# Router slots computed one iteration later, and their rows scattered there

### Which function is being tuned?

```python
    x = x + 0.5 * _L0_ffn_ref(_layernorm(x, axis=-1), L0_ffn_router_w, L0_ffn_w1, L0_ffn_w3, L0_ffn_w2)
    x = x + _L0_attn_ref(_layernorm(x, axis=-1), ...)
    x = x + 0.5 * _L0_ffn_ref(_layernorm(x, axis=-1), L0_ffn_router_w, L0_ffn_w1, L0_ffn_w3, L0_ffn_w2)
    x = x + 0.5 * _L1_ffn_ref(_layernorm(x, axis=-1), L1_ffn_Wg, L1_ffn_bg, L1_ffn_W1, L1_ffn_b1, ...)
    x = x + _L1_attn_ref(_layernorm(x, axis=-1), ...)
    x = x + 0.5 * _L1_ffn_ref(_layernorm(x, axis=-1), L1_ffn_Wg, L1_ffn_bg, L1_ffn_W1, L1_ffn_b1, ...)
# _L0_ffn_ref, routing (8 experts, 2 per token)
        logits = x @ router_w
        top_vals, top_idx = jax.lax.top_k(logits, K)
        importance = jax.nn.softmax(top_vals.astype(jnp.float32), axis=-1).astype(x.dtype)
```

### Which lines change?

In `routers(f)`, `router_slots` of a sequence moves from the middle of iteration s+1 to the head of iteration s+2 on VectorE, and GpSimd's `scatter` of it moves to iteration s+2 as well, still behind `router_rstd`. The order within the attention stages, the order on TensorE and on ScalarE, and all buffers stay.

```diff
@@ GpSimd
                 for i in range(-1, SEQS + 2):
                     if valid(i + 1):
                         router_rstd(f, i + 1)
-                    if valid(i - 1):
-                        scatter(f, i - 1, 0, range(NT))
-                        scatter(f, i - 1, 1, range(NT))
+                    if valid(i - 2):
+                        scatter(f, i - 2, 0, range(NT))
+                        scatter(f, i - 2, 1, range(NT))
                     if f == 0 and i == 0:
                         rest()
@@ VectorE
             def routers(f):
                 for i in range(-1, SEQS + 2):
+                    if valid(i - 2):
+                        router_slots(f, i - 2, 4 + (i - 2) % 2)
                     if valid(i + 1):
                         n = i + 1
                         if f:
@@
                         router_top(f, i - 1, 2 + (i - 1) % 2)
                         router_places(f, i - 1)
                         router_diff(f, i - 1)
-                        router_slots(f, i - 1, 4 + (i - 1) % 2)
                     if valid(i):
                         router_norm(f, i)
                     if valid(i - 1):
```

### Where does the old version spend its time?

The page is one execution under the profiler, slowest core; times in us unless marked ns, Lnnn a source line. Parts: engine busy times, 40 slices in busy tenths (PEclk is TensorE's granted clock), DMA queues, the critical chain, the costliest instruction groups (busy, mean ns, idle before and its releaser), DMA issues.

```text
span 3251.2 us, 74232 instructions
## 1 busy us (share of the span) xinstructions
PE 2452.9 (75%) x24646; PEld 1587.5 (49%) x24646; DVE 2142.8 (66%) x6077; ACT 1627.3 (50%) x3371; POOL 1503.6 (46%) x1644
## 2 busy tenths in 40 slices
PE   1229949888999857732289849999999999958881
PEld 1217737666667646622278713333333333327770
DVE  3537657566666545556567758888888888836665
ACT  0116625444444435521167617766766667646660
POOL 4760043555553356657700074556656652135551
PEclk9999969889989989965599959999999999979996
DMA  8123322222222133222232221111111111012225
GB/s 159 45 59 103 104 74 73 59 67 68 69 67 59 30 95 107 84 85 89 64 90 87 71 62 31 53 38 45 51 37 47 50 36 41 20 45 68 74 72 166
DMA packets 250054, 222.84 MB, mean 69 GB/s; under 512 B 67079, under 2 KB 230669, under 8 KB 249165
## 3 DMA queue, kind: packets, MB, share of 16 engines
q1 hardware_dynamic: 216028, 148.82, 16.7%
q0 software_dynamic: 33664, 69.27, 7.1%
HBM read 114.00 MB, written 107.53 MB: 68 GB/s over the span
## 4 chain that ended last, share of the span: by engine, by line
PE 56%; DVE 11%; issue 10%; ACT 7%; another core or an unknown queue 6%; DMA 4%; SPq 3%; POOL 2%; ACTq 1%; POOLq 0%; DVEq 0%
PE PS L525 10%; PE PS L529 9%; PE PS L705 7%; PE PS L674 5%; PE PS L616 5%; PE PS L653 5%; ACT arena L853 3%; ACT arena L910 2%; PE PS L657 2%; DVE xr L1267 2%; PE PS L723 2%; DVE mxs L1492 2%; PE PS L661 2%; PE PS L551 2%
## 5 line engine op out<-in xcount | busy, mean ns | idle before, releaser
L963 ACT ACTIVATE arena<-PS 128x512 f32<-128x512 f32 (+1 forms) x1344 | 700.7, 586 | 336.2 <-PE PS L674 168.6
L1106 POOL DMA_INDIRECT slot_inputs<-xs,slots x512 | 510.3, 997 | 493.2 <-PE PS L674 218.1
L1492 DVE TENSOR_REDUCE mxs<-PS 128x1 f32<-128x512 f32 x1024 | 651.4, 684 | 127.9 <-PE PS L653 119.6
L1172 POOL DMA_INDIRECT G<-block_outputs,places x256 | 253.5, 990 | 711.6 <-DMA block_outputs<-arena 429.0
L653 PE MATMUL PS<-w,q 96*128 96x512 f16 x1024 | 395.2, 387 | 34.2 <-DVE mxs L1492 32.3
L1115 POOL DMA_INDIRECT choice_outputs<-arena x284 | 300.1, 1057 | 233.3 <-DVE arena L1431 64.6
L674 PE MATMUL PS<-q,w 100*128 100x512 f16 x1024 | 389.6, 383 | 18.5 <-ACT arena L963 15.5
L853 ACT ACTIVATE arena<-PS 128x256 f16<-128x256 f32 (+2 forms) x586 | 255.9, 442 | 292.2 <-PE PS L529 127.9
L1495 DVE TENSOR_REDUCE mxs<-PS 128x2 f32<-128x320 f32 x512 | 241.2, 487 | 215.2 <-PE PS L661 208.8
L529 PE MATMUL PS<-ident,arena 128*128 128x128 f32 x1084 | 208.1, 295 | 168.1 <-DMA arena<-slot_inputs 94.4
L1431 DVE TENSOR_TENSOR arena<-PS,arena 128x256 f16<-128x256 f32 x284 | 120.1, 423 | 246.5 <-ACT arena L853 229.6
(11 more groups left out here) (192 smaller groups left out, 4598.4 us busy)
## 6 DMA issues: line engine op xcount, KB each, us to landing
arena<-slot_inputs SPq DMA_DIRECT2D x284, 129.0 KB
block_outputs<-arena SPq DMA_DIRECT2D x142, 128.0 KB, 1.7
qk_parts<-qk SPq DMA_DIRECT2D x64, 256.0 KB
G<-choice_outputs SPq DMA_DIRECT2D x64, 256.0 KB
q<-qk_parts SPq DMA_DIRECT2D x128, 96.0 KB
slot_inputs<-xs,slots POOLq DMA_INDIRECT x512
qk_parts<-qk SPq DMA_DIRECT2D x64, 128.0 KB
W<-qk_parts SPq DMA_DIRECT2D x128, 48.0 KB
```

Of the source, the lines that this page charges most:

```text
L963: activate(pT[:, u % PTR, 0:n], PS[:, SC0 + u % NSC[a], 0:n], ACT.Exp, scale=SCALE).then_inc(s_pe, 1)
L1106: g.indirect_dma_start(Xs, bass.IndirectOffsetOnAxis(ap=slots[:, s, c, k:k + 1], axis=0), xs[:, n % XSR, c if f % 2 else 0, k], None).then ...
L1492: vec.tensor_reduce(mxs[:, m % 2, p % NT, QROWS + col:QROWS + col + 1], PS[:, MX0 + u % NMX], AX, ALU.max)\
```

### How fast was the old version?

| | |
|---|---|
| median of 3 runs | 3246.24 us (3242.49 to 3254.11) |
| the profiled execution | 3252.95 us, span 3251.2 us |
| GpSimd busy | 1503.6 us (46%) |
| VectorE busy | 2142.8 us (66%) |
| TensorE busy | 2452.9 us (75%) |
| scatter DMA issues (L1106) | 512, 997 ns mean |
| first scatter stage (layer 0) | first issue 26.92 us, last 233.32 us |
| second scatter stage (layer 2) | first issue 1434.13 us, last 1626.82 us |

### What happened to the run time?

Run time stayed within half a per cent, up by 0.31%.

The changed kernel takes 3257.87 us (median of 42 runs) against 3248.23 us for the kernel before, timed beside it as often. The ratio is 1.0031, with a 95% interval of 1.0021 to 1.0041: about 10 us slower, where 13 us less was forecast. The profiled execution took 3256.88 us, with a span of 3255.2 us.

What follows compares the result with a forecast made beforehand. GpSimd, at 11.3 us a sequence, was taken to set the pace in stand-alone router stages; 3246.2 - 14 (third layer) + 0 (first stage), attention stages keeping their order, gave about 3233 us, range 3222 to 3244.

Steps and rivals of the forecast that it cites:

- Some 16 us of GpSimd's idle time can be won: Third layer's router stage: of GpSimd's 14.9 + 6.5 us idle, some 16 us can be won; with the later start, -14 us.
- VectorE's and TensorE's cycle falls to about 10.4 us: Stand-alone router stage: without the positions-product round trip their cycle falls at least 2 us, under GpSimd's 11.3 us a sequence.
- Late start: Third layer's router stage: first scatter stands behind the next sequence's statistics, about 3 us later, less one rstd.
- Layer 0: forecast 0, give or take 3 us: First router stage: one sequence's scatters (10.1 us) move behind GpSimd's 17.85 us gap; later idle about the same, 8 us.
- The strongest way to the other side: Router stages: VectorE's own 3.85 us delay stays, third layer wins nothing, first pays 11 us: 3257 us; slower given 0.06.

### Why was the prediction wrong?

**The main cause.** While GpSimd issues indirect scatters without a pause, TensorE's products (and a little of VectorE's work) are reported done late. The long delays come in long runs: in layer 2, in every kernel tried, those of more than 5 us came 13 us or more after GpSimd's last pause. The kernel before let GpSimd wait once in every sequence; the only late thing was the positions product, by 3.2 us in the mean in layer 2. The change takes away that pause and puts the scatters a sequence further back, and the lateness spread over transposes, product and logits, 2.20 us in the mean of all of them instead of 1.09 us, up to 8.83 us. With layer 2's scatters left out both kernels had 0.01 us everywhere, and there the same reordering made the stage 10.6 us shorter (161.2 against 171.8 us). With the scatters it made it 2.6 us longer, and layer 0's stage 5.4 us (one execution each). So the scatters, and the late completions beside them, turn a gain into a loss; what in the chip makes them late stays open.

**Which half costs.** With the slots moved alone the kernel took 1.0009 times as long as before (0.9992 to 1.0026), with the scatters moved alone 1.0068 times (1.0042 to 1.0094), with both 1.0031 times. Moving the slots alone gains nothing that can be told from the noise, and putting the scatters one iteration further back is the loss. GpSimd's first scatter comes 18.33 us after the first rstd instead of 11.95 us, since it stands behind the next sequence's statistics, and after its last rstd three sequences' scatters (24 issues) are left before the last sequence's, not two. The last three sequences' slots took 43.7 us, against 36.2 us before, 38.6 us with the slots moved alone, 46.2 us with the scatters moved alone, and 21.5 us in the changed kernel without layer 2's scatters. Nearly all of the difference is VectorE standing idle: 27.7 us of these 43.7 us in the changed kernel, against 19.3 us before, 22.8 us with the slots moved alone, 29.1 us with the scatters moved alone and 5.9 us without scatters. That the third sequence of scatters in hand is what keeps GpSimd issuing beside them is argued from the order of the calls; no run tries it by itself.

**Some 16 us of GpSimd's idle time can be won, and the stage gets shorter by them: wrong.** The prediction held GpSimd, at 11.3 us a sequence, for what sets the pace, so that only its waits for VectorE counted (14.9 + 6.5 us before scatters in layer 2). Its waits for VectorE came to 37.0 us in all in that stage before and to 37.8 us in the changed kernel: they moved to the statistics and were not won. Nor does the stage end with the scatters; its end follows the last slots. From them to the first matmul of the expert down projection (block table, eight padding writes, block loads) it takes 25.1 to 26.7 us in layer 2 in every kernel tried, also in the two without a single scatter there (26.5 and 25.1 us). GpSimd's scatters matter through what they do to the chain that makes the slots. In the changed kernel the last scatter of layer 2 ended 208.6 us after the first rstd (205.6 us before), and the last slots at 197.6 us (194.8 us before).

**VectorE's and TensorE's cycle falls to about 10.4 us, even if TensorE needs those 3.85 us: the step that failed.** The prediction took VectorE's 3.85 us of waiting for the positions product as a delay of fixed size, which the reordering takes out of VectorE's chain. It was not fixed: the product's completion is 0.01 us late without scatters and up to 8.83 us late with them, and the transposes and logits, on which the same chain waits, became late too (2.8 and 1.0 us in the mean). Between the fourth and the thirteenth sequence the changed kernel took (153.9 - 47.8) / 9 = 11.8 us a sequence, against 12.3 us before, and GpSimd's own 11.3 us. So half of the forecast gain per sequence was there, and the last three sequences took it back.

**Late start: right in kind, too small.** The first scatter stands behind the next sequence's statistics; forecast 3 us, measured 6.4 us in layer 2. In these first sequences there are no scatters yet, so there was no late completion to save, and GpSimd waited 7.53 us for the statistics.

**Layer 0: forecast 0, give or take 3 us; measured +5.4 us.** The prediction let one sequence's scatters move behind the gap in which VectorE waits for weights, at no cost in the end. They did move, the third sequence's, and started at 76.3 us. With the slots moved alone they started at 71.7 us, also behind it, and the stage lost 1.1 us only. The last slots came at 232.0 us instead of 224.1 us, with completions up to 11.5 us late on the way (one set of transposes); that these make up the difference is not shown for this layer.

**The strongest way to the other side** (the 3.85 us are VectorE's own delay and stay, layer 0 pays 11 us, 3257 us in all) has the measured time nearly exactly, by luck: layer 0's stage paid 5.4 us, and the wait did leave the positions product (55 us of waiting for it in layer 2's stage before, 12 us after). It came back elsewhere.

### What carries over to other kernels?

When a wait is put down to a releaser that the profile can't name, find out what it is before moving the consumer: compare the producer's modelled end with the moment at which two different consumers go on. If it is a delay caused by a neighbour's activity, hiding one consumer of it only moves it to the next. And before counting what a busy engine's idle time is worth, check what the next stage really waits for: here the last sequence's slots and the padding writes and loads behind them, not the 128 scatters.

### What did the runs show of the hardware that was not expected?

- TensorE's completions, with GpSimd issuing one indirect scatter (128 rows) every 1.26 us: on time in the first sequences, then late by up to 8.83 us in layer 2 and 11.54 us in layer 0 (in the kernel before 3.36 and 7.49 us). Some end when GpSimd pauses, several at once (two semaphores at 207.48 and 207.54 us, the last issue having ended at 205.44 us); others end while it goes on, the longest too (11.54 us, ended at 145.66 us, with no pause of GpSimd before 156.0 us). ScalarE's and GpSimd's own completions stayed at 0.01 us; VectorE's rose to 0.25 us in the mean.
- It depends on TensorE's side too: with 5 small matmuls in place of 14, product and transposes were late by 0.01 us under the same scatters in the main part of layer 2's stage; one of the last products was 4.50 us late.
- Which part is shared stays open: these runs don't separate GpSimd's issuing from the data's movement, nor either from the profiler's own recording. The recording suffers under the scatters too: with all of them 87 to 140 of some 430 semaphore events of layer 2's stage are missing from the trace, with half of them 74, and without scatters none. Every timed run here has a recorded span, so none tells how late TensorE would be without a recording. The Trainium skill, SBUF — State Buffer, "Who interferes with whom", holds that a DMA never contends with a compute engine for SBUF and names only a lock between VectorE and GpSimd. No run here was made to show that lock, and with 128 scatters more in the stage TensorE's completions went from 0.01 to 2.20 us late, which that page has no cause for.
- Eight padding writes from SyncE took 10.32 us beside eight scatters that had begun after a pause of 3.8 us, and 27.27 us when most of them fell into a run of scatters that had gone on since 193.3 us. There the first three started 8.5 and 9.2 us apart, and SyncE's register moves between them took 0.70 us each; once the last scatter had been issued, at 233.9 us, the writes started 1.3 to 3.6 us apart, and a move took 0.03 us. That fits the same picture, but was not tried by itself.
